# Per-token attention sums as block-diagonal matmuls, and k written to memory before q is read back

**Profile.** One profiled execution on the slowest core, in us unless ns is written; L12 is line 12 of the kernel. 1 busy time (PEld: TensorE's weight loads), 2 busy tenths in 40 slices (PEclk: granted clock), 3 DMA queues, 4 the chain that ended last, 5 costly groups with the idle time before them and its releaser, 6 DMA issues.

```text
span 192.5 us, 3615 instructions; the slowest of 8 cores (188.8 to 192.5 us)
## 1 busy us (share of the span) xinstructions
PE 169.4 (88%) x1499; PEld 123.5 (64%) x1499; DVE 97.7 (51%) x194; ACT 47.0 (24%) x149; POOL 49.6 (26%) x51
## 2 busy tenths in 40 slices
PE   0399999999899999689999999949999959789993
PEld 0176678876657575559587688736777845557740
DVE  1838266356856797638726449615195720400312
ACT  2013532449663462220066110000202000000000
POOL 0692000002441989517425300000030400020300
PEclk9999999999999999979999999997999975969999
DMA  7799999999995045353604495760000000000002
GB/s 146 241 281 293 311 287 342 315 341 321 254 281 219 0 102 123 85 123 86 159 3 144 132 227 153 165 165 3 0 3 0 3 3 0 3 3 3 0 0 109
DMA packets 10387, 26.13 MB, mean 136 GB/s; under 512 B 1618, under 2 KB 4946, under 8 KB 9604
## 3 DMA queue, kind: packets, MB, share of 16 engines
q1 hardware_dynamic: 8756, 18.70, 34.2%
q0 software_dynamic: 1296, 6.85, 13.3%
q10 hardware_dynamic: 320, 0.36, 0.6%
HBM read 23.81 MB, written 2.10 MB: 135 GB/s over the span
## 4 chain that ended last, share of the span: by engine, by line
PE 70%; DMA 9%; SPq 5%; DVE 5%; ACT 5%; issue 4%; POOL 1%; DVEq 0%; ACTq 0%
PE ps L1214 12%; PE ps L1205 11%; PE ps L694 10%; PE ps L1160 6%; DMA qk_dram<-qk 5%; SPq L944 4%; PE ps L758 4%; DMA kb<-qk_dram 3%; PE ps L1189 3%; PE ps L1179 3%; PE ps L796 3%; PE ps L808 2%; PE ps L773 2%; PE ps L1168 2%; PE ps L737 2%
## 5 line engine op out<-in xcount | busy, mean ns | idle before, releaser
L1205 PEld LDWEIGHTS ps<-xT,gu 128*128 128x128 f32 x176 | 34.7, 197 | 9.5 <-issue 5.2
L1205 PE MATMUL ps<-xT,gu 128*128 128x256 f32 x176 | 40.3, 386 | 0.0
L1214 PE MATMUL ps<-d,h 128*128 128x512 f32 x44 | 25.6, 723 | 0.0
L1089 DVE SCALAR_TENSOR_TENSOR gs<-th,ps 128x256 f32<-128x256 f32 x11 | 4.6, 420 | 38.9 <-ACT th L996 38.9
L341 POOL TENSOR_TENSOR prob<-prob,rsum 128x512 f32<-128x512 f32 x8 | 8.9, 1109 | 41.3 <-DVE rsum L583 41.3
L694 PE MATMUL ps<-xT,w_conv 128*128 128x256 f32 x72 | 19.0, 424 | 0.2 <-ACT xT L420 0.2
L996 ACT ACTIVATE th<-ps 128x256 f32<-128x256 f32 x11 | 4.3, 388 | 56.8 <-PE ps L1205 56.8
L694 PEld LDWEIGHTS ps<-xT,w_conv 128*128 128x128 f32 x72 | 15.0, 213 | 4.6 <-issue 2.1
L1160 PE MATMUL ps<-xT,w 128*128 128x128 f32 x128 | 15.1, 278 | 0.8 <-ACT xT L1000 0.6
L1160 PEld LDWEIGHTS ps<-xT,w 128*128 128x128 f32 x128 | 14.5, 192 | 1.5 <-issue 0.6
L259 DVE SCALAR_TENSOR_TENSOR gu<-pk,gu 128x1408 f32<-128x1408 uint8 x8 | 12.5, 1620 | 5.3 <-ACT gu L372 5.3
(11 more groups left out here) (127 smaller groups left out, 242.3 us busy)
## 6 DMA issues: line engine op xcount, KB each, us to landing
w<-w_in SPq DMA_DIRECT2D x3, 1024.0 KB, 13.4
w_rest<-w_rest_in SPq DMA_DIRECT2D x5, 512.0 KB, 20.2
w_conv<-w_conv_in SPq DMA_DIRECT2D x4, 576.0 KB, 12.2
qk_dram<-qk SPq DMA_DIRECT2D x8, 192.0 KB, 4.1
qb<-qk_dram SPq DMA_DIRECT2D x6, 256.0 KB, 4.9
kb<-qk_dram SPq DMA_DIRECT2D x6, 256.0 KB, 5.5
pk<-gu_packed_in SPq DMA_DIRECT2D x4, 352.0 KB, 12.5
w_rest<-w_rest_in SPq DMA_DIRECT2D x1, 1024.0 KB, 20.4
```

What stands on the lines that cost most here:

```text
L1205: last = pe.matmul(ps[:, MM + m % 2, up * L:(up + 1) * L], gu_tile(m, k, up), xT[:, k, :], start=(k == 0), stop=(k == KD - 1))
L1214: last = pe.matmul(ps[:, ACC + t, :], h[:, n % NH, t * P:(t + 1) * P], d[:, n, 0:D], start=(n == 0), stop=(n == FT - 1), skip_group_check= ...
```

**Starting point.**

| | us |
|---|---|
| time, median of 3 | 195.19 (192.70 to 195.37) |
| the profiled execution, its own time | 194.82 |
| its span, slowest core (of 188.8 to 192.5) | 192.5 |
| PE busy in the span | 169.4 (88%) |
| DVE, ACT, POOL busy | 97.7, 47.0, 49.6 |
| PE share of the chain that ended last | 70% |
| mean granted clock of this core | 0.956 |

**Task.**

```python
def _L1_attn_ref(hidden_states, wq, bq, wk, bk, wv, bv, wl, bl):
    H, D = (32, 16)
    q = (hidden_states @ wq.T + bq).reshape(B, S, H, D)
    k = (hidden_states @ wk.T + bk).reshape(B, S, H, D)
    v = (hidden_states @ wv.T + bv).reshape(B, S, H, D)
    scores = jnp.einsum('bshd,bstd->bsht', q, k) / np.sqrt(D)
    probs = jax.nn.softmax(scores, axis=-1)
    return jnp.einsum('bsht,bstd->bshd', probs, v).reshape(B, S, E)

# the second layer
xn = _layernorm(x)
x = x + _L1_attn_ref(xn, ...) + _L1_ffn_ref(xn, ...)   # ffn: (silu(xn@wg) * (xn@wu)) @ wd, inner width 1376
```

**Change tried.**

- The value rows of a tile, turned as before, are copied by ScalarE (`place`, four activations on 32 partitions each) into a block-diagonal buffer `vb`, which GpSimd has set to zero (two memsets, ahead of `last_qk`). `weighted` then makes one product for each group of four tokens: stationary `vb` (128 x 64), moving T (128 x 32), 32 matmuls for each tile, in fp32, over all 128 rows of the array.
- The result has (token, depth) on 64 partitions. ScalarE copies it to `osb` (`o_copy`, two activations), TensorE transposes it (`transposes_out`, eight for each tile, after `gate_up(8)` and `gate_up(9)`), and `fold` reads these.
- So that four neighbouring tokens stand in one group, the columns of xT are permuted when they are copied from PSUM, and `h` is written back in token order.
- On the SyncE queue all eight writes of q and k come first, then the six loads of `qb`, then the six of `kb`.

```diff
--- before.py
+++ after.py
@@ -97,6 +97,16 @@
 def spread(ap, n):
 
     return ap.unsqueeze(2).broadcast_to([ap.shape[0], ap.shape[1], n])
+
+
+def by_place(ap):
+
+    return ap.rearrange("p (c q g) -> p c q g", q=TPG, g=NG)
+
+
+def by_token(ap):
+
+    return ap.rearrange("p (c g q) -> p c q g", q=TPG, g=NG)
 
 
 def carrier_of(nc, ctx, name):
@@ -886,7 +896,8 @@
     yf, vT = at.row(at.w1, (("yf", [P, NCH, D], F32), ("vT", [P, NCH, D], F32)))
     S, = at.row(at.w1 + third, (("S", [P, NCH, NG, H1], F32),))
     th, gs, h = at.row(at.w1 + 2 * third, (("th", [P, 2, L], F32), ("gs", [P, 2, L], F32), ("h", [P, NH, L], F32)))
-    T, ct, qk3 = at.row(at.stage, (("T", [P, NCH, NG * H1], F32), ("ct", [P, NCH, DH1, H1], F32), ("qk3", [P, NQK, 3, L], BF16)))
+    T, ct, qk3, osb = at.row(at.stage, (("T", [P, NCH, NG * H1], F32), ("ct", [P, NCH, DH1, H1], F32), ("qk3", [P, NQK, 3, L], BF16), ("osb", [P, NCH, OA, OB, H1], F32)))
+    vb = at("vb", [P, NCH, NG, TPG, DH1], F32, at.stage + KEYS_AT + 6 * GU_COLS)
     xT, xn, qb, kb = at.row(at.stage + 32768, (("xT1", [P, KD, L], F32), ("xn1", [P, NT, D], F32), ("qb", [KS, H1, L], BF16), ("kb", [KS, H1, L], BF16)))
     dzt = at("dzt", [P, FT, D // 4], U32, at.rest + 4 * FT * D_ROW)
     rf = at("rf", [P, 2, L], F32, at.rest + 4 * FT * D_ROW)
@@ -903,7 +914,7 @@
     d_in = keep["d_in"]
     names = ("xn_ready1 xt_done1 xT_act1 "
              "qk_full v_full1 hi_ready r_ready mid_ready lo_ready y_ready sc_full1 mx_ready1 sub_ready exp_ready "
-             "vT_ready sum_ready rs_ready p_ready T_ready "
+             "zeroed1 vT_ready v_placed o_ready1 otr_full sum_ready rs_ready p_ready T_ready "
              "av_done1 ct_ready x1c_ready gu_full th_done gs_done h_ready down_done y_done "
              "d_nib d_z_turned d_z_split d_sum d_made")
     s_ = {n: sem(n) for n in names.split()}
@@ -915,7 +926,7 @@
 
     shift, low, ones = (sh[:, n:n + 1].bitcast(U32) for n in (C_SHIFT, C_LOW, C_ONES))
 
-    M_SCORES, M_WEIGHTED = (4, 5), (7, 8)
+    M_SCORES, M_WEIGHTED, M_TURNED = (4, 5), (7, 8), (8, 9)
     LATE = (KD - 1,)
 
     LAG = 3
@@ -923,10 +934,10 @@
 
 
     def projected_in(c, k):
-        return xT[:, k:k + 2, c * P:(c + 1) * P]
+        return xT[:, k:k + 2, c * P:(c + 1) * P].rearrange("p k (q g) -> p k q g", q=TPG)
 
     def turned_in(c, k):
-        return ps[:, XT[c][k // 2], 0:2 * P].rearrange("p (k t) -> p k t", k=2)
+        return ps[:, XT[c][k // 2], 0:2 * P].rearrange("p (k g q) -> p k q g", k=2, g=NG)
 
     def on_sync(sp):
         sp.dma_start(bvb[:], bass.AP(bv1.tensor, 0, [[0, P], [1, D]])).then_inc(const_in, 16)
@@ -934,14 +945,12 @@
 
             sp.wait_ge(s_["lo_ready"], u + 1)
             sp.dma_start(qk_dram[u // NQ, u % NQ].rearrange("w p t -> p w t"), qk3[:, u, :, :]).then_inc(qk_out[u // NQ], 16)
-            if u % NQ == NQ - 1:
-
-                n, dst, parts = ((0, qb, QPARTS), (1, kb, KPARTS))[u // NQ]
-                sp.wait_ge(qk_out[n], 16 * NQ)
-                for place, part in enumerate(parts):
-                    src = bass.AP(qk_dram.tensor, (n * NQ * 3 + part) * P * L, [[HPT * L, DH1], [3 * P * L, NQ], [1, HPT * L]])
-                    own = dst[place:KS:len(parts), :, :].rearrange("p (u h) t -> p u (h t)", h=HPT)
-                    sp.dma_start(own, src).then_inc(qk_in, 16)
+        for n, dst, parts in ((0, qb, QPARTS), (1, kb, KPARTS)):
+            sp.wait_ge(qk_out[n], 16 * NQ)
+            for place, part in enumerate(parts):
+                src = bass.AP(qk_dram.tensor, (n * NQ * 3 + part) * P * L, [[HPT * L, DH1], [3 * P * L, NQ], [1, HPT * L]])
+                own = dst[place:KS:len(parts), :, :].rearrange("p (u h) t -> p u (h t)", h=HPT)
+                sp.dma_start(own, src).then_inc(qk_in, 16)
 
         for t in range(NT):
             sp.wait_ge(s_["y_done"], t + 1)
@@ -969,6 +978,8 @@
         pool.wait_ge(keep["base_full"], NT)
         for n in range(D_SECOND, FT):
             gather(n)
+        for c in range(NCH):
+            pool.memset(vb[:, c].rearrange("p g q d -> p (g q d)"), 0.0).then_inc(s_["zeroed1"], 1)
         for u in range(NQK):
             last_qk(u)
         for f, c in ((normalise, 0), (normalise, 1), (context, 0), (context, 1)):
@@ -987,6 +998,21 @@
             act.wait_ge(s_["sub_ready"], 2 * c + 2)
             v = S[:, c, :, :].rearrange("p g t -> p (g t)")
             act.activation(v, v, ACT.Exp, scale=DH1 ** -0.5).then_inc(s_["exp_ready"], 1)
+
+        def place(c):
+            act.wait_ge(s_["vT_ready"], c + 1)
+            act.wait_ge(s_["zeroed1"], c + 1)
+            for q in range(TPG):
+                r = slice(32 * q, 32 * q + 32)
+                last = act.activation(vb[r, c, :, q, :], vT[r, c, :].rearrange("p (d g) -> p g d", g=NG), ACT.Copy)
+            last.then_inc(s_["v_placed"], 1)
+
+        def o_copy(c):
+            act.wait_ge(s_["av_done1"], c + 1)
+            half = slice(0, TPG * DH1)
+            for hf in range(2):
+                act.activation(osb[half, c, :, 2 * hf:2 * hf + 2, :].rearrange("p a b h -> p b a h"),
+                               ps[half, OUT + hf, :].rearrange("p (b a h) -> p b a h", b=2, h=H1), ACT.Copy).then_inc(s_["o_ready1"], 1)
 
         def gate_tanh(m):
 
@@ -1003,7 +1029,7 @@
             if u + 1 < NQK:
                 qk_high(u + 1)
             qk_mid(u)
-        at = {M_SCORES[0]: (exps, 0), M_SCORES[1]: (exps, 1)}
+        at = {0: (place, 0), 1: (place, 1), M_SCORES[0]: (exps, 0), M_SCORES[1]: (exps, 1), M_WEIGHTED[0]: (o_copy, 0), M_WEIGHTED[1]: (o_copy, 1)}
         for m in range(FT):
             gate_tanh(m)
             if m in at:
@@ -1054,8 +1080,8 @@
 
         def fold(c):
 
-            dve.wait_ge(s_["av_done1"], c + 1)
-            dve.transpose(ct[:, c, :, :].rearrange("p d h -> p (d h)"), ps[:, OUT + c, :]).then_inc(s_["ct_ready"], 1)
+            dve.wait_ge(s_["otr_full"], c + 1)
+            dve.transpose(ct[:, c, :, :].rearrange("p d h -> p (d h)"), ps[:, SC + c, :].rearrange("p (n d) -> p d n", d=DH1)).then_inc(s_["ct_ready"], 1)
 
         def d_nibbles():
             dve.wait_ge(keep["dpk_in"], 16)
@@ -1091,7 +1117,7 @@
             dve.wait_ge(s_["gs_done"], m + 1)
             if m >= NH:
                 dve.wait_ge(s_["down_done"], m - NH + 1)
-            dve.tensor_tensor(h[:, m % NH, :], gs[:, b, :], ps[:, MM + b, L:2 * L], ALU.mult).then_inc(s_["h_ready"], 1)
+            dve.tensor_tensor(by_token(h[:, m % NH, :]), by_place(gs[:, b, :]), by_place(ps[:, MM + b, L:2 * L]), ALU.mult).then_inc(s_["h_ready"], 1)
 
         tile_sum, tile_moments = keep["tile_steps"]
         norm(0)
@@ -1182,13 +1208,20 @@
 
         def weighted(c):
             pe.wait_ge(s_["T_ready"], c + 1)
-            pe.wait_ge(s_["vT_ready"], NCH)
+            pe.wait_ge(s_["v_placed"], c + 1)
+            if c > 0:
+                pe.wait_ge(s_["o_ready1"], 2 * c)
             for g in range(NG):
-                for q in range(TPG):
-                    own = slice(32 * q, 32 * q + 32)
-                    last = pe.matmul(ps[own, OUT + c, :].rearrange("p (d g) -> p g d", g=NG)[:, g, :], T[own, c, g * H1:(g + 1) * H1],
-                                     vT[own, c, :].rearrange("p (d g) -> p g d", g=NG)[:, g, :], start=True, stop=True, skip_group_check=True)
+                last = pe.matmul(ps[0:TPG * DH1, OUT + g // HB, (g % HB) * H1:(g % HB + 1) * H1], vb[:, c, g, :, :].rearrange("p q d -> p (q d)"),
+                                 T[:, c, g * H1:(g + 1) * H1], start=True, stop=True, skip_group_check=True)
             last.then_inc(s_["av_done1"], 1)
+
+        def transposes_out(c):
+            pe.wait_ge(s_["o_ready1"], 2 * c + 2)
+            half = slice(0, TPG * DH1)
+            for n in range(OA):
+                last = pe.transpose(ps[:, SC + c, n * TPG * DH1:(n + 1) * TPG * DH1], osb[half, c, n, :, :].rearrange("p b h -> p (b h)"), idf[half, half])
+            last.then_inc(s_["otr_full"], 1)
 
         def gate_up(m):
             if m == 0:
@@ -1222,6 +1255,8 @@
             project_v(c)
         for m in range(FT):
             gate_up(m)
+            if m in M_TURNED:
+                transposes_out(M_TURNED.index(m))
             if m in M_SCORES:
                 scores(M_SCORES.index(m))
             if m in M_WEIGHTED:
```

**Outcome.** Run time went down by 4.0%.

| | before | after |
|---|---|---|
| time, median | 194.24 us (192.70 to 195.37) | 186.33 us (185.47 to 187.02) |
| ratio | | 0.960 (95% interval 0.956 to 0.963) |
| profiled execution: time, span of its slowest core | 194.82, 192.5 us | 185.98, 184.1 us |
| median of the eight cores' spans | 189.9 us | 182.6 us |
| PE records, PE busy | 1499, 169.4 us | 1131, 167.4 us |

The kernel became 4.0% faster, 7.9 us. (Now and then a whole die of the chip runs at a lower clock for an execution; the ratios, and the medians of the experiments, leave such executions out.)

What follows compares the result with a forecast made beforehand. TensorE was taken to bound the kernel, its matmul chain broken by the wait for k and the weighted sums. Gains of 2.5 + 1.9 + 1.7 + 3.0 = 9.1 us gave 186.1 us, range 182.5 to 190.8.

Steps and rivals of the forecast that it cites:

- k's round trip: Before the first scores: k's writes go ahead of q's loads, kb arrives some 6 us earlier, TensorE's 2.5 us wait goes.
- The clock behind that wait: Four down matmuls after the wait for kb took 3.61 us at a lower clock, later fours 1.72; 1.9 us back.
- The weighted sums: Two stretches with 4.5 us of issue pauses: block-diagonal products without pause, plus transposes, take 8.2 us instead of 9.9; 1.7 gained.
- The clock behind the weighted sums: Matmuls after the two weighted stretches ran slow by 4.6 us in all; about 3 us of it should come back.
- The hidden work: Memsets fit in GpSimd's 6.5 us pause, place and o_copy in ScalarE's waits; permuted copies may cost a few tenths.
- The strongest case against: New matmuls cost 83 ns, transposes 1.5 us a tile, clock stays low; only k's 2.5 us won: about 196.4 us.

**Why the prediction was right.**

**Main cause.** The kernel became faster because TensorE no longer stops. Before, its slowest core stopped three times in the second layer: 2.5 us until k was back from memory (`kb`), and 2.4 and 2.1 us inside the two runs of 128 small products, where the profile shows nothing that it waits for ("issue"). Behind each stop its clock was halved for some microseconds. Of 9.2 us gained on the path of the slowest core, 7.0 are the stops, 5.7 are full clock behind them (the four matmuls of the feed-forward block's down step that follow, "a four" below, took 3.61, 3.71 and 3.37 us and now take 1.91; a gate-up step 4.40, now 3.45; and another four lost 0.2 us), and 3.5 us are given back, since the new products and their transposes are more work for TensorE (9.0 us against 5.5 us busy). The proof is in two runs. With a 2.2 us pause put back into each of the new runs of products the kernel took 198.6 us, 12.2 us more, with the granted clock at 0.5 behind each. With the old small products kept, k's early writes, and the products cut into eight runs of 0.67 us between larger matmuls, it took 183.1 us, less than the changed kernel's 186.3: no pause, and full clock.

**k's round trip, 2.5 us: right.** It was said that the four writes of k, held at 111.2 us behind q's loads, would go at once, and that kb would be there before TensorE wants it. The wait went whole. That kb would come 6 us earlier was too much: it came 3.0 us earlier, at 126.6 instead of 129.7 us. Its loads now overlap q's and take 9.1 us instead of 5.5 to land, with the DMA engines busy throughout. A margin of 1.2 us was left. With the new order alone the kernel took 191.0 us, 2 us less than the kernel before by the ratio (0.7 to 3.4), and its median core 3.8 us less.

**The clock behind that wait, 1.9 us: right, 1.7 measured.** The four took 1.91 us, not the 1.72 us of a four behind a gate-up step: behind any run of small matmuls a four took 0.2 us more at full clock.

**The weighted sums, 1.7 us: mechanism right, size off; 1.0 measured.** A record of 128x64 weights and 32 moving columns was put at about 50 ns, from a row of 83 ns with 128 columns as the bound; it took 60 ns (3.85 us for 64). The transposes were put at 0.8 us a tile and took 0.64. The pauses went whole, as said. The Trainium skill, TensorE: Matmul & The Clock Gate, section "LDWEIGHTS (loading the stationary operand)", prices a load by its columns, which by its figure is an estimate of 53 ns for 64 columns; the trace's 60 ns a record lie near it. The same page of the Trainium skill, section "The mechanism" of its part on packing, says that a load overlaps running matmuls only in another group of rows. The trace fits: the small products, on four row groups in turn, took 10 to 11 ns a record, the block-diagonal ones over all rows 60 ns, though the two differ in columns too.

**The clock behind the weighted sums, 3.0 us of 4.6: too cautious; 4.0 measured.** The discount was for the doubt that thin use of the array keeps the clock low. No run bears that doubt out: the clock stayed at 1.00 through the new products and behind them, and behind runs of 0.67 us of the old ones. The Trainium skill, TensorE: Matmul & The Clock Gate, section "What's actually happening", says that "the default state is throttled, and activity releases the throttle"; the trace agrees for the stops inside the products on the slowest core, with 1.00 up to the end of the first and 0.50 after it. Behind the wait for kb the clock stayed at 1.00 for 2.5 us more, through the scores, and was 0.53 only behind them.

**The hidden work: right by a smaller margin than thought.** It was said that GpSimd's memsets, ScalarE's copies and the permuted copies would cost next to nothing. GpSimd's memsets ended at 97.3 us, ahead of its first need at 100.5. ScalarE's copy into the block-diagonal buffer was thought to fit in its waits; it took 1.11 us for 32x512, 4.4 us a tile, and moved the second gate's tanh from 115.2 to 117.1 us and the third's from 118.6 to 122.0. TensorE still ran through.

**The sum.** 9.1 us were forecast and 9.2 found on the path of the slowest core, 7.9 in the medians. Two misses of about the same size, 0.7 us less in the products and 1.0 us more in the clock, cancelled. That the time, 186.3 us, fell so near the forecast 186.1 is in part luck too: the forecast started from 195.2 us for the kernel before, which then measured 194.2. The strongest case against (the full 83 ns a record, 1.5 us of transposes a tile and a clock that stays low, 196.4 us) failed on all its conditions: 60 ns, 0.64 us, full clock.

**What feeds the pauses.** The instruction queue moves packets of 16 KB, and the pages of the profile show 12 of them before (first line) and 9 after:

```profile
q8 instruction: 12, 0.20, 0.4%
```

```profile
q8 instruction: 9, 0.15, 0.3%
```

TensorE's own records, matmuls and loads, are 2998 and 2262: about 250 for a packet. The kernel before has 16 such pauses on its eight cores. At each of them one packet starts, between 0.5 us before and 0.2 us after TensorE stops; it takes 0.9 to 1.4 us, and TensorE goes on 1.3 to 1.6 us after its end. With k's early writes alone there are 16 more pauses, and TensorE goes on 1.2 to 1.6 us after the packet's end. So the end of a pause follows the end of a packet closely. The Trainium skill, Advanced Engine Details and Errata, section "ISA Cache", states cache lines of 16 KB holding 256 instructions. By that a run of 512 records (256 matmuls and 256 loads) fills two lines, and at 10 to 11 ns for a matmul with its load one line lasts about 1.4 us (an estimate from that page's 256 and the trace's 10 to 11 ns). From a packet's start to TensorE's going on the trace shows 2.2 to 2.9 us, so such a run can use up instructions faster than they come. That the same 512 records ran without a pause when spread over 24 us fits. No run changed the supply of instructions by itself, so this cause is read from the traces and not shown by an experiment.

**What to carry to other kernels.**

Count a stop of TensorE twice: its own length, and the half clock that often follows. Here 7 us of stops cost the slowest core another 5.7 us, so a stop may be worth removing with more work. Before buying that work, try to spread a long run of tiny matmuls between larger ones: here that gained as much without block-diagonal operands, and 1.5 to 3.2 us more.

**What the runs showed of the hardware that was not expected.**

**A pass of VectorE beside a memset.** VectorE's uint32 pass over 128x1408 took 1.01 us before and 3.68 us after, with the same operands. The timelines, the kernel before and then the changed one:

```profile
94.01 1.01 DVE L1063 TENSOR_SCALAR dpk<-dpk,sh 128x1408 uint32<-128x1408 uint32 x1
```

```profile
93.76 3.57 POOL L982 MEMSET vb<- 128x2048 f32 x2
94.40 3.68 DVE L1089 TENSOR_SCALAR dpk<-dpk,sh 128x1408 uint32<-128x1408 uint32 x1
```

It began 0.6 us into GpSimd's two memsets and ended 0.8 us after them. VectorE was idle there before, so it cost nothing. The Trainium skill, Advanced Engine Details and Errata, section "Mode Summary", notes that VectorE's second SBUF port is shared with GpSimd and that their instructions block each other in two-port modes; the trace fits that, though it does not show the mode. No run took the memset away alone. With the old products and no memset the pass took 1.01 us in both other kernels that were profiled; with the new products and the old order of the queue, 3.69 us.

**Strided copies.** ScalarE's copy into the block-diagonal buffer, and VectorE's product with its result written in token order (durations ns min/median/max), in the changed kernel:

```profile
L1007 ACT ACTIVATE vb<-vT 32x512 f32<-32x512 f32 x8 | 8.9, 1106 | 0.1
```

```profile
L1120 DVE TENSOR_TENSOR h<-gs,ps x11: 615/619/882, 113.2 to 174.6; 128x256 f32<-128x256 f32 x11
```

The first costs nearly twice a plain 128x512 copy of ScalarE in this kernel (0.60 us mean), the second 0.62 us against 0.42 with a plain write. Neither reached the path.

**Pause and clock are not in step.** Before, the eight cores waited 1.4 to 2.5 us for kb. On six of them the four behind the scores then took 2.75 to 3.71 us; on two, with waits of 1.5 and 1.9 us, it took 1.91 and 1.92, while a core that waited 1.4 us fell to 3.18. With the old order on the queue and the new products, a wait of 1.0 us was followed by a lowered clock and one of 1.9 us was not. Behind the issue pauses inside the small products, 1.9 to 2.6 us long, the clock fell each time in the kernel before (16 of 16), and in 14 of 16 with k's early writes alone. So the loss of clock is likely behind a stop and not certain; since the slowest core sets the time, it shows nearly whole in the result.
